# Attention's exps normalised on ACT in eight scaled copies, in place of one product on DVE

## What was changed

The product of the 128x8x128 exps with the eight inverse sums, one DVE instruction at step 9, is taken out. ACT writes the same tile in eight copies of 128 columns, each with one inverse sum as its scale, at step 13 of the phase. DVE still takes the reciprocal at step 8, which now signals ACT. The transposes on PE now wait for ACT's copies. Apart from that, the gates' product (128x2x8) becomes two instructions in the scalar form, still on DVE.

```diff
                     if t == 8:
                         e.wait_ge(s_ex, 8 * b + 2 * j + 2)
-                        vv.up(e.reciprocal(prc[:], psm[:]))
-                    if t == 9:
                         if 4 * b + j >= 1:
-                            e.wait_ge(s_ptr, 4 * b + j)
-                        vv.own()
-                        e.tensor_tensor(pn[:], pex[:], prc[:].unsqueeze(2).broadcast_to([128, 8, 128]), ALU.mult).then_inc(s_nm, 1)
+                            e.wait_ge(s_nm, 4 * b + j)
+                        e.reciprocal(prc[:], psm[:]).then_inc(s_rc, 1)
...
                     vv.own()
-                    e.tensor_tensor(gn[:], gex[:], grc[:].unsqueeze(2).broadcast_to([128, 2, E]), ALU.mult).then_inc(s_gn, 1)
+                    for j in range(2):
+                        sc = e.tensor_scalar(gn[:, j, :], gex[:, j, :], grc[:, j:j + 1], None, ALU.mult, ALU.bypass)
+                    sc.then_inc(s_gn, 1)
...
+            def normalised(b, j):
+                e.wait_ge(s_rc, 4 * b + j + 1)
+                if 4 * b + j >= 1:
+                    e.wait_ge(s_ptr, 4 * b + j)
+                for g in range(8):
+                    no = e.activation(pn[:, g, :], pex[:, g, :], AF.Copy, bias=0.0, scale=prc[:, g:g + 1])
+                no.then_inc(s_nm, 1)
...
                     if t == 10:
                         exp_scores(b, P - 2, 1)
+                    if t == 13:
+                        normalised(b, P - 2)
```

More of the change, by code:

```diff
@@ L323, in build_nc @@
         s_ex = sem("s_ex")
+        s_nm = sem("s_nm")
         s_pT = sem("s_pT")
@@ L344, in build_nc @@
         s_mx = sem("s_mx")
-        s_nm = sem("s_nm")
+        s_rc = sem("s_rc")
         s_x1 = sem("s_x1")
```

## The computation

```python
# Mamba: per channel and state, along 2048 tokens
dA = jnp.exp(dt_t[:, :, None] * A)
h = dA * h + (dt_t * x_t)[:, :, None] * B_t[:, None, :]
y = jnp.einsum('bdn,bn->bd', h, C_t)
...
# attention over the heads of one token
att = jnp.einsum('bthd,btgd->bthg', q, k) / np.sqrt(HD).astype(np.float32)
att = jax.nn.softmax(att, axis=-1)
out = jnp.einsum('bthg,btgd->bthd', att, v).reshape(b, t, D)
...
# experts
gate = jax.nn.softmax(h2 @ Wg + bg, axis=-1)
combined = jnp.einsum('btd,edf,bte->btf', h2, We, gate)
```

## Baseline

| what | value |
|---|---|
| median of 3 executions | 4581.97 us (4570.98 to 4729.73) |
| the profiled execution's own time | 4575.27 us |
| its span on the slowest core (core 3) | 4573.7 us |
| spans of the 8 cores | 4538.6 to 4573.7 us |
| DVE busy | 3634.4 us (79%) |
| PE (matmul) busy | 3498.2 us (76%) |
| POOL busy | 3188.5 us (70%) |
| ACT busy | 2668.6 us (58%) |
| chain that ended last, by engine | PE 40%, DVE 21%, issue 16%, ACT 7% |

### Profiler output for the unedited kernel

How to read it: one execution, slowest core, us unless ns; L and a number is a source line. 1 busy time by engine, 2 the same in 40 slices (tenths; PEclk the granted TensorE clock), 3 DMA queues, 4 the chain that set the end, 5 groups by cost and what they waited for, 6 DMA issues and landing times.

```text
span 4573.7 us, 82450 instructions; the slowest of 8 cores (4538.6 to 4573.7 us)
## 1 busy us (share of the span) xinstructions
PE 3498.2 (76%) x24192; PEld 1859.1 (41%) x24192; DVE 3634.4 (79%) x3462; ACT 2668.6 (58%) x5096; POOL 3188.5 (70%) x2016
## 2 busy tenths in 40 slices
PE   0688868017788888888888888888888888888887
PEld 0333323014444444444444444444444444444443
DVE  0666555019898999899899989998999899989981
ACT  0667646018756576666666666666665656566650
POOL 0444434029879788888887888888887977887770
PEclk9998979558789999999999999999999999999999
DMA  8676676972336454546464555646464645464537
GB/s 87 225 256 237 238 209 208 113 118 69 110 126 189 157 178 164 188 145 184 159 190 147 170 180 172 183 153 195 150 189 144 190 156 173 156 192 153 181 136 257
DMA packets 365904, 780.68 MB, mean 171 GB/s; under 512 B 108367, under 2 KB 257487, under 8 KB 323472
## 3 DMA queue, kind: packets, MB, share of 16 engines
q1 hardware_dynamic: 339904, 665.27, 45.7%
q0 software_dynamic: 23008, 101.75, 10.1%
q10 hardware_dynamic: 2560, 8.39, 1.0%
HBM read 691.63 MB, written 143.72 MB: 183 GB/s over the span
## 4 chain that ended last, share of the span: by engine, by line
PE 40%; DVE 21%; issue 16%; ACT 7%; DMA 6%; another core or an unknown queue 4%; POOL 3%; SPq 3%; DVEq 1%; ACTq 0%; POOLq 0%
PE pb L943 16%; DVE h_q L1130 13%; PE pb L721 7%; PE pb L730 5%; DMA z_scr<-z_out 3%; DVE ct L1021 3%; SPq L425 2%; ACT dA L1387 2%; PE F L818 1%; PE G L818 1%; DVE f_pn L1077 1%; POOL diagB L1454 1%; PE G L760 1%; ACT f_pex L1283 1%
## 5 line engine op out<-in xcount | busy, mean ns | idle before, releaser
L1498 POOL TENSOR_TENSOR prod<-h_q,Cbc 128x2048 bf16<-128x2048 bf16 x512 | 2098.5, 4099 | 532.5 <-PE pb L730 452.6
L1130 DVE TENSOR_TENSOR_SCAN h_q<-dA,hstate,pb 128x512 bf16<-128x512 f32 x1536 | 1866.5, 1260 | 121.6 <-PE pb L721 86.3
L1387 ACT ACTIVATE dA<-dt_fm,A_sb 128x512 f32<-128x512 f32 x2048 | 1429.7, 719 | 908.9 <-DVE h_q L1130 901.4
L943 PE MATMUL pb<-f_we,f_h2e 128*128 128x512 bf16 x5120 | 1401.6, 402 | 19.4 <-DMA f_h2e<-yt_scr 14.8
L721 PE MATMUL pb<-diagB,uT 128*128 128x128 bf16 x8192 | 809.2, 228 | 500.9 <-DVE h_q L1130 493.1
L721 PEld LDWEIGHTS pb<-diagB,uT 128*128 128x128 bf16 x8192 | 578.0, 102 | 912.5 <-issue 765.4
L1130 DVE TENSOR_TENSOR_SCAN h_q<-dA,pb 128x512 bf16<-128x512 f32 x512 | 588.8, 1198 | 249.6 <-ACT dA L1387 206.4
L943 PEld LDWEIGHTS pb<-f_we,f_h2e 128*128 128x128 bf16 x5120 | 471.0, 102 | 397.0 <-issue 96.0
L730 PE MATMUL pb<-prod,s_eyebf 128*128 128x512 bf16 x2048 | 549.7, 392 | 12.8 <-POOL prod L1498 12.8
L1021 DVE SCALAR_TENSOR_TENSOR ct<-xs,convw_sb,ct 128x512 f32<-128x512 f32 x384 | 334.0, 871 | 250.0 <-ACT ct L1207 187.6
L1462 POOL TENSOR_TENSOR u_bf<-dt_fm,xc_in 128x512 bf16<-128x512 f32 x128 | 199.0, 1555 | 245.3 <-DMA z_in<-z_scr 184.2
(11 more groups left out here) (149 smaller groups left out, 4043.3 us busy)
## 6 DMA issues: line engine op xcount, KB each, us to landing
f_we<-we_b SPq DMA_DIRECT2D x320, 1024.0 KB, 6.3
win<-win_b SPq DMA_DIRECT2D x128, 512.0 KB, 5.1
f_wa<-wq_b SPq DMA_DIRECT2D x32, 1024.0 KB, 8.7
f_wa<-wo_b SPq DMA_DIRECT2D x32, 1024.0 KB, 8.2
x_tm<-x SPq DMA_DIRECT2D x8, 2048.0 KB, 11.4
xn_scr<-xn_tm POOLq DMA_DIRECT2D x8, 2048.0 KB, 11.2
s_scr<-sx_tm POOLq DMA_DIRECT2D x8, 2048.0 KB, 18.4
z_scr<-z_out POOLq DMA_DIRECT2D x128, 128.0 KB, 4.5
```

The costliest lines, as they stand in the source:

```text
L943: mm = e.matmul(pb[4 + j][:], h2e[use % 4][:, k, j * 128:(j + 1) * 128], webuf[q % NW][:, k, :], start=(first and k == 0), stop=(last and ...
L1130: e.tensor_tensor_scan(h_q[v % 3][:, n % 4, :], dA[g % ND][:], pb[g % 3][:], 0.0 if c % 4 == 0 else hstate[:, i, n:n + 1], ALU.mult, ALU.a ...
L1387: e.activation(dA[g % ND][:], dt_fm[o % 2][:], AF.Exp, bias=0.0, scale=A_sb[:, i * DS + n:i * DS + n + 1]).then_inc(s_da, 1)
L1498: e.tensor_tensor(prod[v % 2][:], h_q[v % 3][:], Cbc[:, 4 * q:4 * q + 4, :], ALU.mult).then_inc(s_prod, 1)
```

## Timing with the edit

New time over old: 0.9677, so faster.

The changed kernel took 0.9677 of the time before, with a 95% interval of 0.9613 to 0.9741: about 148 us saved of 4583 us, between 119 and 177. That is about 4435 us. The plain median of its first four executions is 4508.62 us, because two of them had cores with a granted clock of 0.80 to 0.85 instead of 0.92; the ratio leaves such executions out. Measured again later beside other runs of before, the ratio was 0.9664 (0.9608 to 0.9720).

A forecast was written before the change was run, and what follows sets the result against it. It took DVE to bound the attention phases: up to 177 us off DVE, 70% counted as some 124, less 25 of stalls, about 100 us saved. Forecast 4482 us, between 4415 and 4565.

The forecast's parts named there:

- DVE bounds the attention phases, and loses 144 us of product there.: Attention phases: DVE, busy 109.6 of 113 us, loses 64 products of 2253 ns, 144.2 us in all.
- the sum: Whole kernel: 124 us counted from DVE's saving less 25 us of stalls, about 100 us saved.
- Two short instructions save about 33 us at the gates.: Gates on DVE: 16 products take 38.6 us; if the scalar form does not wait, about 33 us are saved.
- Of what DVE saves, 70% counts, since PE and POOL are near their own bounds.: Whole kernel: of up to 177 us taken off DVE, 70% counts, some 124 us.
- Stalls of 20 to 30 us behind ACT's copies.: Attention phases: PE's transposes wait later for ACT's copies, 0.3 to 0.5 us a phase, 20 to 30 us in all.
- The way to the other side: copies so late that PE holds the state products for 3 us a phase.: Attention phases: late copies hold PE's state products and dA buffers run dry, eating all DVE saves; about 4600 us.

## Afterwards

### Why the prediction was right, and where it was off

The main cause: in the attention phases DVE was busy 109.6 of 113 us, so that about every microsecond taken from it came out of the time. The change took 146 us from DVE's busy time (mean of the eight cores) and the kernel became 148 us faster (119 to 177), ratio 0.9677. A DVE instruction of the product's bare length that waits for nobody (a maximum over a constant tile, 1189 ns), put back at the product's place, brought the ratio from 0.9677 to 0.9889; the product itself put back, its waits included, brought it to 1.0099.

The prediction said 4482 us, within 4415 to 4565, and faster, and about 4435 us were measured; the direction and the bound it named were right, and the size of about 100 us was too small. Point by point:

- *DVE bounds the attention phases, and loses 144 us of product there.* Right: with the attention part alone the kernel took 0.961 of the time before, about 179 us less (141 to 217), for 173 us less of DVE. In that, and in the 146 us of the whole change, are 24 us that the sum did not have: the experts' row products on DVE, which the change doesn't touch, became shorter.
- *Two short instructions save about 33 us at the gates.* This step failed, with the wrong sign. It made it a condition that the scalar form doesn't wait, and then counted the 33 us with the rest. It waits: DVE's time for the gates rose from 38.2 to 58.9 us (means of the eight cores), and the gates' part alone made the kernel slower, 1.0046 of before (1.0004 to 1.0089).
- *Of what DVE saves, 70% counts, since PE and POOL are near their own bounds.* Mis-sized: about all of it counted, as seven runs showed whose DVE busy time lay between 173 us under and 19 us over that of before. POOL's near-bound was partly an effect of the product: the POOL instruction u_bf fell from 1555 to 1158 ns when the product left, 51 us in all. The experts' row products on DVE fell too, from 2434 to 2247 ns, but not for want of the product's waits: with a maximum that never waits in the product's place they were as long as before (2476 ns). They were short (287 to 290 us in all, means of the eight cores, against 311 to 315) only in the kernels with nothing in that place.
- *Stalls of 20 to 30 us behind ACT's copies.* Not refuted and not shown: PE waited 25.6 us for the copies, and without the copies the kernel took 0.9633 of before against 0.9664 with them, 14 us less, where the intervals allow from nothing to some 45. The copies fit because ACT waited 901 us for scans in front of the dA tiles, and eight of them take 2.43 us and not the 2.9 us assumed.
- *The way to the other side: copies so late that PE holds the state products for 3 us a phase.* It did not happen: PE's wait for the copies was 0.4 us a phase (25.6 us over 64).

So the too large sum for the gates (33 us that were not there, and some 20 us lost) hid a too small share for attention and the missing 24 us. That 4435 us lay inside the range is in part luck: with the gates' loss known, the same sum would have given about 60 us saved (70% of 124, less 25), and the forecast would have been further off.

What made the product long: its shortest run was 1191 ns and its mean 2253, so of its 144 us some 76 (64 times 1191 ns) were work and 68 were waiting for POOL. A product with both inputs in SBUF waited (up to 3236 to 3345 ns), and lengthened POOL's u_bf (up to 2149 to 2155 ns), in every profile that had it; the maximum with one input took 1181 to 1197 ns throughout. The Trainium skill says so, on the page "SBUF — State Buffer", section "Who interferes with whom": a DVE instruction with two SBUF inputs contends with a GpSimd instruction that reads SBUF, and whichever comes second is blocked until the first ends, while a maximum of this kind (`tensor_reduce`) never contends on trn2. The rows agree with both halves. Yet the waits are no separate gain: a microsecond of DVE counted about the same with waits in it (148 us for 146) as without (the maximum cost 97 us, 62 to 132, for 76 us of its own and 28 us by which it lengthened the experts' row products).

Open: the granted clock rose with the pace, from 0.93 to 0.98 in the attention stretch, as PE's wait for scans ahead of the state products fell from 493 to 375 us in all. Both clocks are means over a stretch in which the clock was granted now at 2.4 and now at 1.2 GHz. Whether the higher clock added to the gain, or only came with it, no run tells apart. The size of it can be estimated: in the profile of the kernel with the maximum the cores of the two dies (halves of the chip) had different granted clocks:

```profile
die 0 (median of its cores): 4510.8 us, clock 0.913
die 1 (median of its cores): 4537.3 us, clock 0.892
```

That is 26.5 us for 0.021. The mean clock of the eight cores rose from 0.907 to 0.920 with the change, which at that price is an estimated 16 us of the 148: the clock can be a small part of the gain, not the main cause.

### What to carry to other kernels

Where one engine is busy nearly all of a stretch, count what a change takes from it at full value, waits included, and look at that stretch rather than at the chain of waits: the chain of the whole execution gave the product 1% and PE 40%, and taking the product off DVE gave 3.9%. Ask of each short instruction what it waits for: splitting one that waits into two can make two waits, however few elements it has. An engine that idles for the bound one, as ACT did for the scans, can take over work of its size at little cost (here 14 us, within the noise, for 156 us of copies), if the work lies where that engine is ahead.

### What the runs showed of the hardware that was not expected

The scalar form on DVE waits at POOL as the product does, and the second of two can wait anew. The gates' row after the change (shortest, median, longest ns) has 219 ns as the shortest for 8 columns, but over 5 us as the longest:

```profile
L1096 DVE TENSOR_SCALAR f_gn<-f_gex,f_grc x32: 219/2025/5340, 1194.9 to 4317.3; 128x8 f32<-128x8 f32 x32
```

In the timeline of the first block after the change, POOL's next product begins 0.37 us after the first of the two and ends just before the second does:

```profile
1194.18 1.14 POOL L1478 TENSOR_TENSOR ytot<-pr_s,z_in 128x512 bf16<-128x512 f32 x1
1194.66 0.16 DVE L1093 RECIPROCAL f_grc<-f_gsm 128x2 f32<-128x2 f32 x1
...
1194.92 4.44 DVE L1096 TENSOR_SCALAR f_gn<-f_gex,f_grc 128x8 f32<-128x8 f32 x2
1195.29 4.04 POOL L1508 TENSOR_TENSOR prod<-h_q,Cbc 128x2048 bf16<-128x2048 bf16 x1
```

By their single records the first gate instruction ends 0.03 us after ytot (0.43 us long), and the second 0.03 us after the whole product (4.09 us). The same place before the change, with one instruction, took 0.43 us, where the mean of the 16 was 2.41:

```profile
1195.67 0.43 DVE L1097 TENSOR_TENSOR f_gn<-f_gex,f_grc 128x16 f32<-128x16 f32 x1
```

Not every second instruction fares so. Over the eight cores of this profile the first of a pair took over 0.3 us in 15 of 16 pairs on each core, and the second in 24 of 128; it mostly took 0.22 us, beginning as the product on POOL ended that the first had waited for. Those 24, of over 4 us each, come to 15 us on the mean of the cores, most of the 21 us by which the gates' DVE time rose.

The Trainium skill, on the page "SBUF — State Buffer", section "Who interferes with whom", names `tensor_scalar` among the forms that can take the pair of ports shared with GpSimd; the rows agree, at 8 columns as well.

The other surprise is the length of small ScalarE copies:

```profile
L1291 ACT ACTIVATE f_pn<-f_pex,f_prc x512: 384/387/391, 1074.8 to 4258.1; 128x128 bf16<-128x128 f32 x171
```

Each takes 384 to 391 ns by its row, but eight of them back to back take 2.43 us, 304 ns apiece: by their single records each begins some 292 ns after the one ahead of it, before that has ended.
